# One state-space mixer, its decay scan cut from 386 to 257 columns a head: the off-diagonal block formed on ScalarE, and the weighting set behind the next convolution

### What is the reference?

```python
x, Bm, Cm = ...            # after projection, causal convolution of 4 taps, silu
dt = softplus(dt + dt_bias)                         # (16, 257, 32 heads)
a  = exp(dt * -exp(A_log))
db = dt[..., None, None] * x[..., None] * Bh[:, :, :, None, :]
states = associative_scan(combine, (a, db), axis=1)[1]   # s_l = a_l s_(l-1) + db_l
y = einsum('blhps,blhs->blhp', states, Ch) + D * x
y = y * silu(z); y = y * rsqrt(mean over a group of y*y + eps) * norm_w
return y @ W_out + b_out
```

### What was edited?

The three blocks of the decay matrix are laid out anew: sources 128 to 255 (129 columns), then sources 0 to 127 with targets 0 to 127, then sources 0 to 127 with targets 128 to 256. DVE scans the first 257 columns. The third block is, for each source, its decay up to token 127 times the running product of a from token 128 on; that product is made once, in the preparation, and ACT multiplies it in with `spread_tail`, 4 operations a unit. `spread_tail` stands behind `pair_x` and ahead of `deviation`, in unit 7 behind `deviation`. `weigh` waits for it and stands behind the next unit's convolution, ahead of `output`. The rows of a land in one buffer `raw`, whose next load waits for the scans and for `spread_tail`. B is kept once, not in four zero-padded copies, and C . B contracts over 32 rows.

```diff
-LC = 2 * L - P
+L1 = L - P
+LC = L + L1
...
-            A(keep["a"][:, :, 0:L], sq[:, 0, :, :], ACT.Exp).then_inc(soft_act, 1)
+            A(keep["a"][:, :, L1:L], sq[:, 0, :, 0:P], ACT.Exp).then_inc(soft_act, 1)
+            A(keep["a"][:, :, 0:L1], sq[:, 0, :, P:L], ACT.Exp).then_inc(soft_act, 1)
...
-            dve.wait_ge(soft_act, 3)
-
-            nc.vector.tensor_copy(keep["a"][:, :, L:LC], keep["a"][:, :, P:L]).then_inc(a_ready, 1)
+            dve.wait_ge(soft_act, 4)
+            nc.vector.memset(xc[:, 0, 0, 0:L1], 0.0).then_inc(a_ready, 1)
+            nc.vector.memset(keep["a"][:, :, L1:L1 + 1], 0.0).then_inc(a_ready, 1)
+            dve.wait_ge(a_ready, 2)
+            for i in range(4):
+                nc.vector.tensor_tensor_scan(keep["a"][:, i, L:LC], keep["a"][:, i, 0:L1], xc[:, 0, 0, 0:L1], 1.0,
+                                             ALU.mult, ALU.add).then_inc(a_ready, 1)
+            dve.wait_ge(a_ready, 6)
             nc.vector.memset(keep["a"][:, :, 0:1], 0.0).then_inc(a_ready, 1)
-            dve.wait_ge(a_ready, 2)
-            nc.vector.memset(keep["a"][:, :, L:L + 1], 0.0).then_inc(a_ready, 1)
...
-        bz = sb("m_bz", [P, 2, 4, L])
+        bs = sb("m_bs", [P, 2, L])
         cs = sb("m_cs", [P, 2, L])
         xt = sb("m_xt", [P, 2, 2, 2 * P])
+        raw = sb("m_raw", [P, GH, LC])
         dec = sb("m_dec", [P, 2, GH, LC])
...
-            def decays(n, b, g, s):
-                sp.dma_start(dec[:, s, :, :].rearrange("p h l -> p (h l)"),
+            def decays(b, g):
+                sp.dma_start(raw[:, :, :].rearrange("p h l -> p (h l)"),
                              scratch["a"].rearrange("b (g h) l -> b g (h l)", h=GH)[b, g].partition_broadcast(P)
-                             ).then_inc(dec_in[s], 16)
-
-            decays(0, 0, 0, 0)
+                             ).then_inc(raw_in, 16)
+
+            decays(0, 0)
...
-                        if not (static(b) and b == 0 and g == 0):
-                            sp.wait_ge(heads_done, u)
+                        sp.wait_ge(scanned, GH * u + GH)
+                        sp.wait_ge(spread, GH * u + GH)
                         if g < GROUPS - 1:
-                            decays(u + 1, b, g + 1, (g + 1) % 2)
+                            decays(b, g + 1)
                         else:
-                            decays(u + 1, b + 1, 0, 0)
...
-                        nc.tensor.matmul(py[q][rows, 0:L], xt[:, s, 0, cols], dec[:, s, h, 0:L], start=True, stop=False)
-                        ins = nc.tensor.matmul(py[q][rows, P:L], xt[:, s, 1, cols], dec[:, s, h, L:LC], start=False, stop=True)
+                        nc.tensor.matmul(py[q][rows, 0:L], xt[:, s, 0, cols], dec[:, s, h, L1:LC], start=True, stop=False)
+                        ins = nc.tensor.matmul(py[q][rows, P:L], xt[:, s, 1, cols], dec[:, s, h, 0:L1], start=False, stop=True)
                 ins.then_inc(heads_done, 1)
...
-                            pe.wait_ge(tailp_done, b + 1)
+                            pe.wait_ge(tailp_done, 4 * b + 4)
                             nc.tensor.matmul(pg[:, 400:408], ones[:, :], tailp[:, :, :].rearrange("p t r -> p (t r)"),
                                              start=True, stop=True)
                         if g == 1:
                             pe.wait_ge(tailw_done, 2 * b + 2)
-                        nc.tensor.matmul(pg[:, 0:L], bz[:, g // 4, g % 4, 0:P], cs[:, g // 4, :], start=True, stop=True)
-                        nc.tensor.matmul(pg[:, L:L + L1], bz[:, g // 4, g % 4, P:2 * P], cs[:, g // 4, P:L],
-                                         start=True, stop=True).then_inc(cb_done, 1)
+                        of = slice(SD * (g % 4), SD * (g % 4) + SD)
+                        nc.tensor.matmul(pg[:, L1:LC], bs[of, g // 4, 0:P], cs[of, g // 4, :],
+                                         start=True, stop=True, tile_position=(SD * (g % 4), 0))
+                        nc.tensor.matmul(pg[:, 0:L1], bs[of, g // 4, P:2 * P], cs[of, g // 4, P:L], start=True, stop=True,
+                                         tile_position=(SD * (g % 4), 0)).then_inc(cb_done, 1)
...
-                for r in range(4):
-                    rows = slice(SD * r, SD * r + SD)
-                    ins = A(bz[rows, :, r, :], acc[rows, 1, :, :], ACT.Silu)
-                ins.then_inc(activated, 1)
+                A(bs[:, :, :], acc[:, 1, :, :], ACT.Silu).then_inc(activated, 1)
+
+            def spread_tail(n, s):
+
+                act.wait_ge(scanned, GH * n + GH)
+                if not (static(n) and n < 2):
+                    act.wait_ge(heads_done, n - 1)
+                for h in range(GH):
+                    A(dec[:, s, h, L:LC], raw[:, h, L:LC], ACT.Identity, scale=dec[:, s, h, L - 1:L]).then_inc(spread, 1)
...
                     half = Mamba.out_half(b, g)
                     if g == GROUPS - 1:
                         deviation(tile + nt, q + nt, u - 2)
+                        spread_tail(u, g % 2)
                         if not last(b):
                             pair_bc(tile + 1, q + 1, b + 1, 0)
...
                         pair_x(tile + x, q + x, b, g + 1)
+                        spread_tail(u, g % 2)
                         if not starts:
                             deviation(tile + nt, q + nt, u - 2)
                         silu_x(Mamba.pair(b, g + 1), (g + 1) % 2, b, g + 1)
...
-            def scan(n, s, count):
-
-                dve.wait_ge(dec_in[s], count)
+            def scan(n, s):
+
+                dve.wait_ge(raw_in, 16 * n + 16)
                 if not (static(n) and n < 2):
                     dve.wait_ge(heads_done, n - 1)
                 for h in range(GH):
-                    nc.vector.tensor_tensor_scan(dec[:, s, h, :], dec[:, s, h, :], ident_ps[:, :], 0.0,
+                    nc.vector.tensor_tensor_scan(dec[:, s, h, 0:L], raw[:, h, 0:L], ident_ps[:, :], 0.0,
                                                  ALU.mult, ALU.add).then_inc(scanned, 1)
 
             def weigh(n, s):
 
                 dve.wait_ge(cb_done, n + 1)
-                dve.wait_ge(scanned, 4 * n + 4)
+                dve.wait_ge(spread, GH * n + GH)
                 TT(dec[:, s, :, :], dec[:, s, :, :], bcast(pg[:, 0:LC], 1, GH), ALU.mult).then_inc(weighted, 1)
 
...
-                TT(tailp[:, :, :], bz[:, :, :, L - 1], bcast(cs[:, :, L - 1], 2, 4), ALU.mult).then_inc(tailp_done, 1)
+                for r in range(4):
+                    of = slice(SD * r, SD * r + SD)
+                    TT(tailp[of, :, r], bs[of, :, L - 1], cs[of, :, L - 1], ALU.mult).then_inc(tailp_done, 1)
...
             def batch(b):
                 for g in range(GROUPS):
                     u = 8 * b + g
                     tokens(u, g % 2, b, g)
-                    weigh(u, g % 2)
                     tile, nt = Mamba.base(b, g), Mamba.norm(b, g)
                     if g < GROUPS - 1:
                         convolve(Mamba.pair(b, g + 1), (g + 1) % 2, 2 * (g + 1), tile)
+                    weigh(u, g % 2)
                     if not (static(b) and b == 0 and g == 0):
                         output(u - 1, (g - 1) % 4, (g - 1) % 8)
                     if not Mamba.starts(b, g):
@@ -1259,7 +1274,7 @@
                         tail_weights(b)
...
-                        scan(u + 1, (g + 1) % 2, 16 * (4 * b + (g + 1) // 2 + 1))
+                        scan(u + 1, (g + 1) % 2)
```

More of the change, by code:

```diff
@@ L392, in _ @@
             sp.dma_start(nw[:, :], t["norm_w"]).then_inc(small_in, 16)
-            sp.dma_start(keep["ident"][:, 0:L], t["ident"]).then_inc(small_in, 16)
-            sp.dma_start(keep["ident"][:, L:LC], t["ident"][:, 0:L - P]).then_inc(small_in, 16)
+            sp.dma_start(keep["ident"][:, 0:L1], t["ident"][:, 0:L1]).then_inc(small_in, 16)
+            sp.dma_start(keep["ident"][:, L1:L], t["ident"][:, 0:P]).then_inc(small_in, 16)
             def load_h(i, g):
@@ L423, in _ @@
             four(3)
-            sp.wait_ge(a_ready, 3)
+            sp.wait_ge(a_ready, 7)
             for g in range(4):
@@ L726, in sem @@
             return ctx.enter_context(nc.semaphore("m_" + name))
-        L1 = L - P
         PB = Mamba.BANKS
@@ L753, in mamba_phase @@
         pi = [ctx.enter_context(nc.psum_tensor(f"m_pi{i}", [P, 512], F32)) for i in range(PB)]
-        ident_ps = ctx.enter_context(nc.psum_tensor("m_ident", [P, LC], F32))
+        ident_ps = ctx.enter_context(nc.psum_tensor("m_ident", [P, L], F32))
         pt = ctx.enter_context(nc.psum_tensor("m_pt", [P, 2, 2 * P], F32))
@@ L761, in mamba_phase @@
         ident_there = sem("ident_there")
-        dec_in = [sem(f"dec_in{i}") for i in range(2)]
+        raw_in = sem("raw_in")
         piece_in, piece_out = ([sem(f"piece_{x}{j}") for j in range(3)] for x in ("in", "out"))
@@ L771, in mamba_phase @@
         squared, hi_done, lo_done, h1_done = sem("squared"), sem("hi_done"), sem("lo_done"), sem("h1_done")
```

(23 more changed lines are left out.)

### What does the profiler show before the change?

The page is one execution under the profiler, slowest core; times in us unless marked ns, Lnnn a source line. Parts: engine busy times, 40 slices in busy tenths (PEclk is TensorE's granted clock), DMA queues, the critical chain, the costliest instruction groups (busy, mean ns, idle before and its releaser), DMA issues. The chain is left out here.

```text
span 3469.7 us, 63938 instructions
## 1 busy us (share of the span) xinstructions
PE 2900.4 (84%) x23688; PEld 2429.3 (70%) x23688; DVE 2256.3 (65%) x3306; ACT 1587.5 (46%) x2768; POOL 1111.1 (32%) x1242
## 2 busy tenths in 40 slices
PE   0554738988898889888988898876999999999999
PEld 0553526776777677767776677753888888888888
DVE  8994969888877878797878887855322322332331
ACT  0112636666665756566656666645322322322231
POOL 3661404443444345444544353430000000000100
PEclk9999969999999999999999999987999999999999
DMA  2035632222222222222222222214000000000000
GB/s 56 0 49 137 227 80 89 80 83 84 86 86 80 89 77 98 71 86 89 99 71 74 89 98 80 86 50 158 13 13 26 13 14 26 13 14 23 16 13 13
DMA packets 86299, 230.21 MB, mean 66 GB/s; under 512 B 10400, under 2 KB 28320, under 8 KB 85792
## 3 DMA queue, kind: packets, MB, share of 16 engines
q1 hardware_dynamic: 83744, 217.92, 19.6%
q10 hardware_dynamic: 2304, 8.42, 0.7%
HBM read 179.25 MB, written 47.06 MB: 65 GB/s over the span
## 5 line engine op out<-in xcount | busy, mean ns | idle before, releaser
L874 PE MATMUL m_pi<-m_xn,w_hi 128*128 128x257 f16 x4608 | 799.2, 278 | 52.4 <-ACT m_acc L1010 34.8
L874 PE MATMUL m_pi<-m_xn,w_lo 128*128 128x257 f16 x2304 | 636.2, 276 | 0.0
L874 PEld LDWEIGHTS m_pi<-m_xn,w_hi 128*128 128x128 f16 x4608 | 444.7, 99 | 144.3 <-ACT m_acc L1010 43.4
L1172 DVE SCALAR_TENSOR_TENSOR m_acc<-m_xb,m_cw,m_acc 128x257 f32<-128x257 f32 x960 | 439.3, 526 | 98.5 <-ACT m_acc L1010 98.4
L1190 DVE TENSOR_TENSOR_SCAN m_dec<-m_dec,m_ident 128x386 f32<-128x386 f32 x512 | 444.6, 930 | 62.9 <-DMA m_dec<-scratch_a 61.7
L1611 ACT ACTIVATE f_sg<-f_pg,ws_ug 128x257 f32<-128x257 f32 x256 | 122.2, 477 | 730.4 <-PE f_pg L1526 730.2
L1663 DVE SCALAR_TENSOR_TENSOR f_mid<-f_pu,ws_ug,f_sg 128x257 f32<-128x257 f32 x256 | 124.3, 485 | 439.5 <-PE f_pu L1526 439.5
L1526 PE MATMUL f_pg<-f_x,ug_hi 128*128 128x257 f16 x2048 | 355.8, 274 | 16.6 <-issue 9.6
L1526 PE MATMUL f_pu<-f_x,ug_hi 128*128 128x257 f16 x2048 | 356.2, 274 | 0.0
L1280 POOL TENSOR_TENSOR m_tailx<-m_xs,m_tailw 128x2 f32<-128x2 f32 x128 | 24.5, 191 | 882.1 <-DVE m_yg L1223 788.5
L874 PE MATMUL m_pi<-m_yn_hi,o_hi 128*128 128x257 f16 x1024 | 282.4, 276 | 5.5 <-POOL m_yn_lo L1298 5.5
(11 more groups left out here) (220 smaller groups left out, 6195.9 us busy)
## 6 DMA issues: line engine op xcount, KB each, us to landing
m_dec<-scratch_a SPq DMA_DIRECT2D x128, 772.0 KB, 4.1
p_wst<-in_W_in SPq DMA_DIRECT2D x16, 576.0 KB, 5.0
p_hb<-scratch_h SPq DMA_DIRECT2D x16, 514.0 KB, 6.0
scratch_xn<-p_xsp ACTq DMA_DIRECT2D x16, 514.0 KB, 4.6
m_xn<-scratch_xn SPq DMA_DIRECT2D x16, 514.0 KB, 4.4
m_hb<-scratch_h SPq DMA_DIRECT2D x32, 257.0 KB, 3.7
scratch_h<-m_h SPq DMA_DIRECT2D x32, 257.0 KB, 3.6
f_h<-scratch_h SPq DMA_DIRECT2D x16, 514.0 KB, 4.3
```

The costliest lines, as they stand in the source:

```text
L874: ins = nc.tensor.matmul(dst, w(k), x(k), start=k == 0 and m == 0, stop=k == k_tiles - 1 and m == 2)
L1172: STT(out=acc[:, slot, j, :], in0=xb[:, slot, j, k:k + L], scalar=cw[:, c + j, k:k + 1], in1=acc[:, slot, j, :], op0=ALU.mult, op1=ALU.add ...
```

### How fast was the old version?

| | |
|---|---|
| time, median of 3 runs | 3474.03 us (3473.42 to 3475.41) |
| profiled execution: its own time / its span | 3471.31 us / 3469.7 us |
| busy over the span: PE, DVE, ACT, POOL | 2900.4, 2256.3, 1587.5, 1111.1 us |
| 1000 to 1300 us (mixer), of 300 us: PE, DVE, ACT, POOL | 259.18, 245.81, 189.55, 129.71 us |
| 2500 to 3470 us (feed-forward), of 970 us: PE, DVE | 956.19, 284.68 us |
| all scans, `m_dec`, x512 | 444.6 us, 930 ns each; idle before them 62.9 us, most of it for the DMA of a |
| granted TensorE clock, 1000 to 1300 us | 0.96 of full speed |

### What did the forecast say?

It took TensorE's output projection to fill units 2 and 3 and DVE to set units 4 to 6; losses of 2.5 + 1.75 + 0.9 = 5.2 us a batch, 83 us in 16 batches, gave 3557 us, range 3490 to 3605.

### Faster or slower?

The kernel now needs 5.7% more time.

The changed kernel takes 3670.23 us (median of 4 runs, 3666.7 to 3672.13) against 3473.73 us for the kernel before (median of 4), a ratio of 1.0569 with a 95% interval of 1.0555 to 1.0582: 196.5 us slower. Its profiled span is 3668.8 us against 3469.7 us.

A forecast was written before the change was run, and what follows sets the result against it.

The forecast's parts named there:

- ACT's four operations: New ACT work of 129 columns each, ahead of deviation and silu: one about 310 ns, four in a pipeline about 0.9 us.
- Slower was forecast: Whole kernel: 3557 us predicted, with chance 0.77 for slower, 0.05 for within 0.2% and 0.18 for faster.
- DVE's saving would buy nothing: Units 2 and 3, filled by TensorE's output projection: DVE time saved worth nothing; units 4 to 6: together about nothing.
- The saving itself: DVE's scans cut from 386 to 257 columns: 930 to about 640 ns each, some 1.17 us a unit, 150 us in all.
- Units 4 to 6 together about nothing: DVE's units: a gain of 0.3 to 0.4 us, but the first, starting with an idle DVE, loses 0.9.
- the sum: Loss at the batch's edge, units 7, 0 and 1: 2.5 + 1.75 + 0.9 = 5.2 us a batch, 83 us in 16 batches.
- one way out of the convolution, to the silu: Units 4 to 6: the silu's 1.28 us wait for the convolution, slack that shrinks to a gain of 0.3 to 0.4 us.
- Unit 7: Batch's edge: weighting needs ACT's four operations behind the deviation, starts 2.5 us later; output, gate and next batch's B and C tiles follow.
- Units 0 and 1: Unit 0: weighting behind the convolution pushes the tail weights by 1.75 us; unit 1: ACT's 0.9 us added before its silu.

### Why was the prediction right in direction and wrong in size?

The main cause of the measured 196.5 us is where the change puts work in the engines' lists, not how much work there is. With all of its work kept, but the weighting back ahead of the next convolution and ACT's four operations ahead of the evacuation of x, the kernel took 3513.65 us against 3477.71 us, so 161 of the 196.5 us were gone. With the weighting alone moved, in the kernel before, it took 3585.75 us against 3481.08 us: 104.7 us. What the places bring with them is in these sums: a lower TensorE clock, shown in two of a batch's eight units, and a slower convolution in one. The remaining part of the 161 belongs to the place of ACT's operations or to the two together; that place was not run alone.

**Slower was forecast, and that held.** So did the reading, for most units, that DVE's saving would buy nothing: with the scans made long again in the changed kernel, the time was 3672.86 us against its 3670.23 us, though DVE was busy 138 us more.

**The saving itself** was given as 1.17 us a unit and 640 ns a scan "by length"; a straight proportion would give 619 ns. The scans took 660 ns, and four of them 2.37 us instead of 3.44: 1.07 us.

**ACT's four operations** were put at 0.9 us, by interpolating the length between two operations without a scale that is read per partition. They took 1.27 us (395 ns each). The Trainium skill, "ScalarE: Activation LUTs", section "What ACT_TABLE_LOAD costs", gives 186 ns plus 0.833 ns an element with immediate operands, about 93 ns more for each operand that is one value a partition, and an overlap of about 93 ns between neighbours. That makes an estimate of 386 ns each and 4 x 386 - 3 x 93 = 1267 ns, and the trace agrees.

**"Units 4 to 6 together about nothing" is the step that failed.** They grew by 3.1 us in the mean of the batches (0.5 + 1.4 + 1.1), the largest single miss of the sum. I had followed one way out of the convolution, to the silu, where taking the weighting away from in front looked like a gain. The other way, weighting, output, gate, square and the next evacuation of x, became longer by one weighting: 10.41 us instead of 8.68 from the convolution's start to the end of that evacuation, which is as long as DVE's own list was (10.45 us), so nothing of DVE's saving was left. Three costs then came to light. In unit 4 DVE stands before the convolution until x is there, 1.8 us before and 3.9 after: the weighting had filled that wait. With the weighting moved alone the output of that unit came 8.33 us behind the unit's start instead of 6.66. In unit 5 it was TensorE's clock (below), and in unit 6 the convolution itself, 3.92 us instead of 2.78. The latter follows the weighting's place: it took 3.91 us with the weighting moved alone and 2.87 with both places ahead.

An engine's list is worked in order, so a job that fills a wait costs nothing, and behind the wait it costs its full length. The Trainium skill, "PSUM — Partial Sum Buffer", section "Engine vs sequencer instructions", says that the queues of ACT, DVE and GpSimd are strictly first in, first out. The trace agrees: with the weighting moved alone, DVE stood for 3.57 us before the convolution, though the scans and the product C . B, all that the weighting behind it needed, had been finished 3.7 us before the convolution began.

**Unit 7** was put at 2.5 us. The weighting now begins 4.42 us behind the unit's start (its `m_xt`, the DVE step that takes the transposed x), before it was 0.58, and the unit takes 4.0 us more in the mean. The mechanism was right: the weighting waits for ACT's operations behind the deviation, and output, gate and the next batch follow. With both places ahead unit 7 took 2.5 us less, and with the third block on GpSimd 2.7 less. These are the rows of the changed kernel, DVE and then ACT:

```profile
1357.02 0.66 DVE L1194 TENSOR_TENSOR m_xt<-m_pt,dt_tok 128x512 f32<-128x512 f32 x1
1361.44 1.76 DVE L1210 TENSOR_TENSOR m_dec<-m_dec,m_pg 128x1544 f32<-128x1544 f32 x1 [3.76 <-ACT m_dec L1050]
...
1360.14 1.26 ACT L1050 ACTIVATE m_dec<-m_raw,m_dec 128x129 f32<-128x129 f32 x4
```

**Units 0 and 1** were put at 1.75 and 0.9 us. Unit 0 grew by 1.5 us in the mean, near what was said, and the tail weights came 11.86 us behind the unit's start instead of 10.50. Unit 1 grew by 2.2 us, and not by ACT's operations in front of the silu alone: behind its longer wait for the tail weights TensorE ran at a lower clock, x came late, and DVE stood for 3.4 us before the convolution where it had not stood at all. (The silu of unit 1 had waited 0.20 us for the convolution before, so it did not follow with no idle.) Unit 2, of which nothing was said, grew by 1.5 us.

**TensorE's clock had no term in the sum.** The change makes TensorE wait longer: for the silu 83.1 us before and 119.7 after, for the tail weights 18.6 and 25.4, for the squares that the norm sums 17.8 and 37.7. The 23688 matmuls were busy for 3020.4 us instead of 2900.4. In unit 5 the granted clock around the start of the unit was 1.00 in all 16 batches before; after, it was 0.76 in 14 of them, with 12.0 us for the unit, and 1.00 in two, with 10.6. Behind the tail weights, in unit 1, it was 1.00 in 15 batches before and 0.50 to 0.70 in 15 after. With twelve matmuls put into the wait for the silu in five of a batch's eight units of the changed kernel, the clock of unit 5 was 1.00 everywhere and the unit 1.3 us shorter; in unit 1, batches with 1.00 took 11.3 us and the others 12.9 or more. From these differences I estimate the clock's part at 14 x 1.45 + 15 x 1.6 = 44 us. It lies inside what the two places cost: with both ahead, the clock was 1.00 in both units in all batches and TensorE was busy for 2951.6 us. The kernel with the matmuls added had an excess of 130 us instead of 196.5, but 3.0 of the 4.0 us a batch that it gained came with the end of a gap of some 3 us ahead of TensorE's first matmul of a batch, which the kernel before has as well; they are no measure of the clock. The Trainium skill, "TensorE: Matmul & The Clock Gate", section "What's actually happening", says that the slow state is the default and that activity releases it; the trace agrees for one wait, with a granted clock of 1.00 while TensorE was busy for 0.66 of 2 us, and 0.68, 0.50 and 0.96 in the three busy stretches that followed.

The sum was 5.2 us a batch; measured were 12.5 in the mean of the batches, and 3.1 of the missing 7.3 lie in units 4 to 6.

**What fell on the way.** After the result I took ACT's operations for the main cause. With the third block on GpSimd and ACT free of it, the excess was still 162.5 us, though GpSimd's own work is in that figure.

### What carries over to other kernels?

Before a job is moved in an engine's list, look at what the engine was doing there: if the next job had an idle time in front (here 98.5 us ahead of the convolution), the job was filling a wait, and behind it the job costs its length on every way that passes the engine. Follow all ways out of the place, also the one that comes back through other engines to the same wait. Where a change adds waits to TensorE, add a term for its clock: twelve matmuls in a short wait made unit 5 shorter by 1.3 us. And where an experiment gains, look at which place gained: three quarters of what the added matmuls gave back came with the end of a gap that the kernel before has too, and not from the waits that they filled in unit 5.

### What did the runs show of the hardware that I had not expected?

- Half clock outlasts the wait that brought it on: after a stretch with TensorE busy for 0.66 of 2 us it lasted through most of the next 4 us, 10 to 12 matmuls in 2 us; after a stretch with 0.60 of 2 us, 12 us later, it did not come at all. Over the batches it came in 14 of 16 at the first place.
- In 12 of 16 batches TensorE's first matmul of a batch started 3.0 to 3.8 us after its operand was there in the kernel before (2.6 to 3.4 in the changed one), with no releaser in the profile; with 60 more matmuls in a batch's list it started within 0.5 us. The cause is open.
- The six steps of a convolution took 3.92 us on DVE in unit 6 instead of 2.78 before, and GpSimd worked on the rotation tiles during 2.4 us of it, before during 0.5. With the third block on GpSimd all convolutions took 486.7 us instead of 453.3. Both fit a cost of DVE and GpSimd working at the same time; no run isolates it.
- Two ACT operations with a per-partition scale and without, of like length, differ by more than their length: 129 columns with one took 395 ns, where a line between 203 ns (one column) and 629 ns (514 columns) gives 309. No run changes the scale alone.
